# Two aggregation hops rebuilt: compared bf16 rows, three-part picks, results in place, x kept in device memory

### What does this kernel compute?

```python
def _agg(entity_emb, relation_emb, head, tail, relation_type):
    n_entities = entity_emb.shape[0]
    head_emb = entity_emb[head]
    tail_emb = entity_emb[tail]
    rel_emb = relation_emb[relation_type]
    ricci = _l2_normalize(tail_emb + rel_emb)
    hyper_head = expmap0(head_emb)
    hyper_tail = expmap(tail_emb, hyper_head)
    hyper_rel = expmap(rel_emb, hyper_head)
    res = project(mobius_add(hyper_tail, hyper_rel))
    res = logmap(res, hyper_head) + ricci * 1e-07
    res = jax.nn.relu(res)
    sums = jnp.zeros((n_entities, res.shape[-1]), res.dtype).at[head].add(res)
    counts = jnp.zeros((n_entities,), res.dtype).at[head].add(1.0)
    return sums / jnp.clip(counts, 1.0, None)[:, None]
...
for _ in range(N_HOPS):
    e = _agg(e, relation_emb, head, tail, relation_type)
    e = _l2_normalize(e)
    entity_res_emb = RES_LAMBDA * entity_res_emb + e
...
x = _layernorm(x + entity_res_emb)
```

### What was edited?

The transposed one-hots are no longer made on TensorE. Once, the lane and relation numbers of all slots are transposed and stored in device memory as two bf16 rows. For each half block a DMA broadcasts 2048 numbers of them to 128 (lanes) and 96 (relations) partitions, and VectorE compares them in place with the partition's number. The node table is split into three bf16 parts that add up to the float32 value, and a pick is three bf16 matmuls that add up in PSUM; the relation table's three parts lie on 96 partitions, so that one bf16 matmul picks a relation. The one-hots for the sums stay float32, are made in the same block that uses them, and have one buffer in place of two; their comparison reads the row of lane numbers from PSUM. The scalar steps act on 32 tiles at once in place of two halves that alternate. The scaled vectors overwrite the picked and gathered ones, and `v1` is gone. x is stored, its SBUF space serves as the running result, and it is loaded again for the last normalization. The scratch space of the software DMA queue is set to 8192 bytes.

The diff, cut to its core:

```diff
--- before.py
+++ after.py
@@ -35,6 +35,8 @@
 RB = 4
 TW = 104
 T_REL, T_SQ, T_ALPHA, T_P2, T_S, T_NORM, T_USED = 64, 96, 97, 98, 99, 100, 101
+T_PICK = T_S + 1
+AHEAD = 8
 LN_EPS = 1e-5
 TINY = 1e-15
 TANH_ONE = 7.99881172180175781
...
+            ch.do(dve.tensor_copy(parts[:, :, 0, :], tab[:, :, 0:T_PICK]))
+            ch.do(dve.tensor_tensor(rest[:, :, :], tab[:, :, 0:T_PICK], parts[:, :, 0, :], ALU.subtract))
+            ch.do(dve.tensor_copy(parts[:, :, 1, :], rest[:, :, :]))
+            ch.do(dve.tensor_tensor(parts[:, :, 2, :], rest[:, :, :], parts[:, :, 1, :], ALU.subtract))
...
+def rows_phase(nc, g, rel_tab, rel_parts, lane_rel, rows_l, rows_r, x_kept):
...
+        @block.tensor
+        def _(pe):
+            for k, name in enumerate(("lane_b", "rel_b")):
+                for c in range(n):
+                    ins = pe.transpose(p_rows[k][:, c, :], g[name][:, c * P:(c + 1) * P], g["ident_b"][:, :])
+                ins.then_inc(turned, 1)
...
+            ch.do(dve.tensor_copy(rel_parts[0:NREL3, :], rel_tab[:, :]))
+            ch.do(dve.tensor_tensor(rest[:, :], rel_tab[:, :], rel_parts[0:NREL3, :], ALU.subtract))
+            ch.do(dve.tensor_copy(part[0][:, :], rest[:, :]))
+            ch.do(dve.tensor_tensor(part[1][:, :], rest[:, :], part[0][:, :], ALU.subtract))
+            dve.sem_inc(split, 1)
+            for k in range(2):
+                dve.wait_ge(turned, k + 1)
+                ch.do(dve.tensor_copy(stage[k][:, :, :], p_rows[k][:, :, :]))
+                dve.sem_inc(staged, 1)
...
+        @block.sync
+        def _(sp):
+            store_nodes(sp, x_kept, g["x"], D, stored)
+            sp.wait_ge(split, 1)
+            for k in range(2):
+                sp.dma_start(rel_parts[(k + 1) * NREL3:(k + 2) * NREL3, :], part[k][:, :]).then_inc(stored, 16)
+            for k, rows in enumerate((rows_l, rows_r)):
+                sp.wait_ge(staged, k + 1)
+                sp.dma_start(rows.rearrange("o (c p e) -> (o p) c e", p=P, e=P), stage[k][:, :, :]).then_inc(stored, 16)
+            sp.wait_ge(stored, 96)
+
...
+def hop_phase(nc, g, parts, rel_parts, lane_rel, rows_l, rows_r, table, acc, tag):
...
+        SPAN = BT * P
         idx = [sb(f"h_idx{q}" + tag, [P, W], U32) for q in range(2)]
-        hot = [sb(f"h_hot{q}" + tag, [P, W, P]) for q in range(2)]
-        rhot = [sb(f"h_rhot{q}" + tag, [P, W, NREL3], BF16) for q in range(2)]
+        hot = sb("h_hot" + tag, [P, W, P])
+        rhot = sb("h_rhot" + tag, [P, W, NREL3], BF16)
         tg = [sb(f"tail{q}" + tag, [P, W, TW]) for q in range(2)]
-        hg = [sb(f"head{q}" + tag, [P, W, T_USED]) for q in range(2)]
+        hg = [sb(f"head{q}" + tag, [P, W, T_PICK]) for q in range(2)]
         rg = [sb(f"rel{q}" + tag, [P, W, D + 2]) for q in range(2)]
         tr = [sb(f"t_dot_r{q}" + tag, [P, W]) for q in range(2)]
-        hot_t = [sb(f"hot_t{k}" + tag, [P, 4, P]) for k in range(2)]
-        rhot_t = [sb(f"rhot_t{k}" + tag, [NREL3, 4, P]) for k in range(2)]
-        v1, v2 = sb("v1" + tag, [P, W, D]), sb("v2" + tag, [P, BT, D])
+        hot_t = [sb(f"hot_t{h}" + tag, [P, BT, P], BF16) for h in range(2)]
+        rhot_t = [sb(f"rhot_t{h}" + tag, [3 * NREL3, BT, P], BF16) for h in range(2)]
+        v2 = sb("v2" + tag, [P, BT, D])
         sc = sb("sc" + tag, [P, 38, W])
-        p_turn = [ps(f"h_turn{k}" + tag, [P, 4, P]) for k in range(2)]
-        p_rturn = ps("h_rturn" + tag, [NREL3, 4, P], BF16)
         p_head = [ps(f"h_head{k}" + tag, [P, 4, P]) for k in range(2)]
-        p_rel = ps("h_rel" + tag, [P, 4, P])
+        p_rel = [ps(f"h_rel{k}" + tag, [P, 4, P]) for k in range(2)]
         p_sum = ps("h_sum" + tag, [P, 2 * BG, D])
+        p_row = ps("h_row" + tag, [P, 512])
         gathered = [sem(f"h_gathered{q}" + tag) for q in range(2)]
-        both = shared(g, ["h_" + n for n in ("hot_done", "turned", "kept", "picked", "taken", "sum_done", "tails_used", "turn",
+        rows_in = [sem(f"h_rows_in{h}" + tag) for h in range(2)]
...
+        @block.sync
+        def _(sp):
+            with sp.Fori(0, NW) as b:
+                for h in range(2):
+                    hold(sp, turn, picked, (b * 2 + h) * H + (AHEAD - H))
+                    at = bass.ds((b * 2 + h) * SPAN, SPAN)
+                    sp.dma_start(hot_t[h][:, :, :].rearrange("p t e -> p (t e)"),
+                                 rows_l[:, at].broadcast_to([P, SPAN])).then_inc(rows_in[h], 16)
+                    sp.dma_start(rhot_t[h][:, :, :].rearrange("p t e -> p (t e)"),
+                                 rows_r[:, at].broadcast_to([3 * NREL3, SPAN])).then_inc(rows_in[h], 16)
 
...
 
         @block.tensor
         def _(pe):
-            def turn_quad(b, q, k):
-                hold(pe, turn, kept, b * Q + (k + 1))
-                for j in range(4):
-                    pe.transpose(p_turn[k % 2][:, j, :], hot[q][:, 4 * k + j, :], g["ident"][:, :])
-                hold(pe, turn, kept, b * Q + (k + 2))
-                for j in range(4):
-                    ins = pe.transpose(p_rturn[:, j, :], rhot[q][:, 4 * k + j, :], g["ident_b"][:, :])
-                ins.then_inc(turned, 1)
-
-            def pick(b, q):
-
-                hold(pe, turn, hot_done, b * 2 + 1)
-                turn_quad(b, q, 0)
-                for k in range(Q):
-                    if k + 1 == Q // 2:
-                        hold(pe, turn, hot_done, b * 2 + 2)
-                    if k < Q - 1:
-                        turn_quad(b, q, k + 1)
-                    hold(pe, turn, kept, b * Q + (k + 1 + SEED))
-                    hold(pe, turn, taken, b * Q + (k + 1))
-                    if k % 2 == 0:
-                        chunk = chunks(pe, g["map"][1], b * (2 * BG // PACK) + k // 2)
-                    for m in range(2):
-                        for j in (2 * m, 2 * m + 1):
-                            pe.matmul(p_head[k % 2][:, j, 0:T_USED], hot_t[k % 2][:, j, :],
-                                      tab[:, bass.ds(chunk[2 * (k % 2) + m], 1), 0:T_USED], start=True, stop=True)
-                    for j in range(4):
-                        ins = pe.matmul(p_rel[:, j, 0:D + 2], rhot_t[k % 2][:, j, :], rel_tab[:, :], start=True, stop=True)
-                    ins.then_inc(picked, 1)
+            def pick(b):
+                for h in range(2):
+                    hold(pe, turn, hot_done, b * 2 + (h + 1))
+                    for i in range(H):
+                        k = h * H + i
+                        hold(pe, turn, taken, b * Q + (k + 1))
+                        if k % 2 == 0:
+                            chunk = chunks(pe, g["map"][1], b * (2 * BG // PACK) + k // 2)
+                        for j in range(4):
+                            for part in range(3):
+                                pe.matmul(p_head[k % 2][:, j, 0:T_PICK], hot_t[h][:, 4 * i + j, :],
+                                          parts[:, bass.ds(chunk[2 * (k % 2) + j // 2], 1), part, :], start=(part == 0), stop=(part == 2))
+                        for j in range(4):
+                            ins = pe.matmul(p_rel[k % 2][:, j, 0:D + 2], rhot_t[h][:, 4 * i + j, :], rel_parts[:, :], start=True, stop=True)
+                        ins.then_inc(picked, 1)
 
             def body(b, q, it, left):
                 if left:
-                    pick(b + 1, 1 - q)
+                    pick(b + 1)
                 hold(pe, turn, added, b + 1)
                 for j in range(W):
                     if j % BT == 0:
+                        hold(pe, turn, edge_hot, b * 2 + (j // BT + 1))
                         hold(pe, turn, relu_done, b * 2 + (j // BT + 1))
-                    ins = pe.matmul(p_sum[:, j // 2, :], hot[q][:, j, :], v1[:, j, :], start=(j % 2 == 0), stop=(j % 2 == 1))
+                    ins = pe.matmul(p_sum[:, j // 2, :], hot[:, j, :], hg[q][:, j, 0:D], start=(j % 2 == 0), stop=(j % 2 == 1))
                     if j % BT == BT - 1:
                         ins.then_inc(sum_done, 1)
 
-            pick(0, 0)
+            pe.sem_inc(picked, AHEAD)
+            pe.sem_inc(sum_done, SEED)
+            pick(0)
             all_blocks(pe, NW, body)
 
         NORM, T, INV, A1, A2, HV, VV = 0, 2, 4, 6, 8, 10, 14
 
         @block.scalar
         def _(act):
-            def keep(b, k):
-                hold(act, turn, turned, b * Q + (k + 1))
-                act.activation(hot_t[k % 2][:, :, :], p_turn[k % 2][:, :, :], ACT.Copy).then_inc(copied, 1)
-                act.activation(rhot_t[k % 2][:, :, :], p_rturn[:, :, :], ACT.Copy).then_inc(copied, 1)
-                act.wait_ge(copied, 2)
-                act.sem_clear(copied)
-                act.sem_inc(kept, 1)
-
             def quad(b, q, k):
-
-                if k < Q - 1:
-                    keep(b, k + 1)
-                hold(act, turn, picked, b * Q + (k + 1))
-                act.activation(hg[q][:, 4 * k:4 * k + 4, :], p_head[k % 2][:, :, 0:T_USED], ACT.Copy).then_inc(copied, 1)
```

(237 more changed lines are left out.)

3 lines of the change are left out of this document (2 added, 1 removed).

### What does the profiler show before the change?

How to read it: one execution, slowest core, us unless ns; L and a number is a source line. 1 busy time by engine, 2 the same in 40 slices (tenths; PEclk the granted TensorE clock), 3 DMA queues, 4 the chain that set the end, 5 groups by cost and what they waited for, 6 DMA issues and landing times. The chain is left out here.

```text
span 23036.3 us, 227800 instructions
## 1 busy us (share of the span) xinstructions
PE 13667.7 (59%) x54195; PEld 9627.4 (42%) x54196; DVE 16339.0 (71%) x35518; ACT 3024.6 (13%) x5332; POOL 13004.1 (56%) x12782
## 2 busy tenths in 40 slices
PE   0033334666666666657777433347777776888886
PEld 0033332222222222223333333346666665777775
DVE  8744447999999999987776222247777776777777
ACT  0011110000000000000000000012222222222232
POOL 0188886666666666647665377734444443445443
PEclk9999996555555555558887555555555555555555
DMA  4033331111111111121112011141111111111111
GB/s 177 20 70 69 69 69 30 24 24 24 24 24 24 25 24 24 24 22 29 27 27 20 14 26 26 26 28 24 24 24 24 24 24 23 24 24 24 24 24 21
DMA packets 1053965, 748.37 MB, mean 32 GB/s; under 512 B 759499, under 2 KB 869579, under 8 KB 1053283
## 3 DMA queue, kind: packets, MB, share of 16 engines
q0 software_dynamic: 419904, 437.84, 11.3%
q1 hardware_dynamic: 633504, 305.73, 5.7%
HBM read 534.01 MB, written 204.86 MB: 32 GB/s over the span
## 5 line engine op out<-in xcount | busy, mean ns | idle before, releaser
L734 PE MATMUL p_rad<-w_stack,hid_t 99*128 99x512 bf16 (+1 forms) x6656 | 3082.5, 621 | 1981.5 <-DVEq L824 1070.7
L1343 POOL DMA_INDIRECT tail<-ball,h_idx x3328 | 3628.4, 1090 | 1010.7 <-issue 982.5
L806 DVE TENSOR_REDUCE red<-prod 128x96 f32<-128x1536 f32 x1664 | 2900.5, 1743 | 3.5
L734 PEld LDWEIGHTS p_rad<-w_stack,hid_t 99*128 99x128 bf16 (+1 forms) x6656 | 776.5, 133 | 3927.2 <-issue 3926.0
L335 POOL DMA_INDIRECT rec_a<-rec,slot x1600 | 1987.9, 1242 | 517.5 <-issue 489.1
L690 POOL DMA_INDIRECT rec_b<-l_rcb x1600 | 1918.1, 1199 | 570.8 <-issue 514.4
L1094 POOL DMA_INDIRECT l_xg<-h_tab,l_idx x1664 | 1569.8, 943 | 995.4 <-issue 506.8
L1373 PE MATMUL h_head<-ball_nodes,hot_t 128*128 x6656 | 1685.7, 432 | 721.2 <-issue 587.8
L942 PE MATMUL l_sum<-outer,l_hot 128*128 128x512 f32 x3328 | 1698.0, 675 | 649.9 <-DVEq L987 649.9
L928 POOL DMA_INDIRECT l_xg<-x_tab,l_idx x1664 | 1570.0, 944 | 810.4 <-issue 504.9
L668 POOL DMA_INDIRECT l_xg<-in_x,l_idx x1664 | 1577.6, 948 | 525.2 <-issue 475.4
(11 more groups left out here) (353 smaller groups left out, 23051.0 us busy)
## 6 DMA issues: line engine op xcount, KB each, us to landing
rec_a<-fill SPq DMA_DIRECT2D x128, 728.0 KB, 19.4
l_rec<-rec_a SPq DMA_DIRECT2D x104, 896.0 KB, 4.8
tail<-ball,h_idx POOLq DMA_INDIRECT x3328
t<-in_type SPq DMA_DIRECT2D x100, 500.0 KB
l_xg<-in_x,l_idx POOLq DMA_INDIRECT x1664, 2.4
l_xg<-x_tab,l_idx POOLq DMA_INDIRECT x1664, 2.4
l_xg<-h_tab,l_idx POOLq DMA_INDIRECT x1664, 2.4
rec_a<-rec,slot POOLq DMA_INDIRECT x1600
```

Of the source, the lines that this page charges most:

```text
L734: ins = pe.matmul(p_rad[j % 2][:, h * 512:(h + 1) * 512], hid_t[j // 4 % 2][0:K3 + 3 * (1 - i), j % 4, i, :], w_stack[i][0:K3 + 3 * (1 - i ...
L806: ch.step(dve.tensor_reduce(red[:, j, :], prod[j % 3][:, :, :], AX, ALU.add))
L1343: pool.indirect_dma_start(tg[q][:, j, :], None, table[:, :], bass.IndirectOffsetOnAxis(ap=idx[q][:, j:j + 1], axis=0)).then_inc(gathered[q ...
```

### What were the times without the change?

| | |
|---|---|
| median of 3 runs | 23048.99 us (23044.52 to 23053.49) |
| the profiled execution's own time | 23038.21 us |
| its span | 23036.3 us |
| PE busy over the span | 13667.7 us (59%) |
| DVE busy | 16339.0 us (71%) |
| ACT busy | 3024.6 us (13%) |
| POOL busy | 13004.1 us (56%) |
| 18,000 to 18,400 us (in a hop): PE, DVE, ACT, POOL busy | 320.43, 302.46, 120.39, 185.00 us of 400 |
| granted TensorE clock there | 0.50 |
| DMA share there | 0.10 |

### What did the forecast say?

VectorE was taken to set the pace in the hops; a net 4 to 5.4 us a block, 420 to 560 us over 104 blocks, less about 110 us once, gave 22,690 us, range 22,490 to 22,940.

### What happened to the run time?

Change in run time: -1.2%.

The changed kernel takes 22772.84 us (median of 6 runs, 22763.5 to 22776.29) against 23046.76 us of the kernel before, timed beside it: a ratio of 0.988, 95% interval 0.9867 to 0.9893, 274 us less. The forecast was 22,690 us, 22,490 to 22,940.

The account below looks back on a forecast made before the run.

Parts of the forecast that it names:

- The mechanism that was forecast: In the hops, VectorE's waits for ScalarE, late through TensorE's half-clock transposes and float32 picks, end: 9.8 us a block at stake.
- The waits go: VectorE's three long waits for ScalarE in a block: 7.3 us gone, plus about 1.2 us of the third.
- The four new compares: VectorE's path in each block: four compares of 2048 bf16 elements add 2.5 to 4.2 us.
- Whole-width scalar steps: VectorE's 94 dependent scalar steps a block: slightly costlier than pairs of halves, some 1.5 us a block.
- Small gaps around the compares: VectorE's block, around the two float32 compares moved into waits: some 0.9 us of gaps gone.
- The work done once: Outside the blocks: three-part table split, stored rows and x's round trip add about 110 us once.
- The feared way to a slower kernel: VectorE's block: compares at float32 rate, 9.2 us, plus waits for row broadcasts; near 23,250 us; chance of slower 0.09.

### Why was the prediction right?

The forecast was a gain of some 360 us, the measured gain is 274 us, inside the range given. The kernel before took 23046.76 us, the changed one 22772.84 us. The mechanism that was forecast is the one that the runs show; two smaller terms of the sum failed, and errors in the other direction hid a part of them.

**The main cause** of the gain is the end of VectorE's waits for ScalarE, and those waits came from TensorE's slow float32 picks. In the kernel before VectorE, which sets the pace of a hop, waited 5.9 us a block before the roots, 2.5 us at the logarithm and 1.1 us at the tanh, because ScalarE serves the picks and these requests in one order and each of its quads waited 3.2 us for TensorE. With bf16 matmuls for the picks as the only edit to the kernel before (same matmul count for the heads as in the change, tables rounded; a quad of TensorE fell from 5.7 to 3.2 us) the kernel took 22430.69 us, 617 us less. The other way round, with two idle copies a quad on ScalarE and 40 idle transposes that bring a quad of TensorE in the changed kernel from 1.7 back to 5.8 us, 8.0 us of waits a block came back and the kernel took 23548.02 us; with the same copies and only 14 transposes (3.2 us a quad) it took 22802.81 us.

Point by point, for a block of VectorE (72.09 us before, 68.98 us after):

- *The waits go.* Forecast 8.5 us (7.3 at the first two in program order, tanh and roots, and 1.2 at the third, the logarithm). Measured: from 9.5 us (1.1, 5.9 and 2.5, means over the hops) to 1.0 us. Right. Two things share it. The relief of TensorE took the larger part: with the picks alone made cheaper the three waits fell to 4.1 us. The two float32 compares for the sums, which now run while ScalarE works (the fill), cover what ScalarE needs by itself even when it is free, a table load of 1.28 us and the handovers: with them moved behind the waits the kernel took 22984.21 us, 211 us more, 2.1 us a block.
- *The four new compares cost 2.5 to 4.2 us.* Measured 3.40 us. Right, and almost wholly on the path (3.27 us): without them the kernel took 22423.37 us, 349 us less.
- *Whole-width scalar steps cost 1.5 us more than pairs of halves.* Measured 2.6 us (24.7 against 22.1 us of steps up to the logarithm's use, waits and compares taken out). This term was mis-sized, and it is the larger of the two that failed. It was worked out from the durations of one step (188 and 221 ns), but what counts is the distance from start to start: 0.225 us for a whole step against 0.21 us for a pair of halves, 0.26 against 0.23 us for steps of 64 elements, and for reciprocals 0.59 against 0.48 us and 0.39 against 0.29 us. With the halves put back the kernel took 22541.93 us, 231 us less (2.2 us a block); the other 0.4 us is not explained.
- *Small gaps around the compares go, 0.9 us.* This is the second term that failed. The compares, with their gaps, took 6.7 us before (14.30 less 7.57 us of additions, taken to be as long as after) and 6.6 us after (2.63 + 2.59 + 1.36): 0.1 us. The handovers of 0.2 to 0.3 us stand at their new places too.
- *The work done once adds 110 us.* Measured 34.5 us (20.6 + 7.6 + 6.3). The split of the table into three parts takes 18.8 us of VectorE's time before each hop, but it runs while the table is being stored: VectorE's wait at the start of the second hop fell from 13.8 to 2.2 us.

So 8.5 of waits, 0.1 of gaps and 0.4 of scaling and heads, which nobody had forecast, come to 9.0 us; less 3.4 and 2.6 that leaves 3.0, near the measured 3.1. The forecast had 4 to 5.4, but its own terms (7.3, 1.2 and 0.9 us gained, 2.5 to 4.2 and 1.5 us paid) give 3.7 to 5.4; its lower end was rounded the wrong way. The two errors in the block (1.1 and 0.8 us, some 200 us over 104 blocks) outweigh the 75 us that the work done once came out cheaper and the some 40 us of scaling and heads. That these partly cancelled is luck: the two errors alone would have left a gain of some 160 us.

The feared way to a slower kernel, compares at the float32 rate (9.2 us a block) and waits for the row transfers, did not occur: a compare took 0.74 to 0.79 us, and VectorE waited 5.0 us for rows in 4,000 us.

What was not seen ahead is that the change gives back over half of what its first part earns. Where the gain of 617 us went: the compares take 349 us and the wide steps 231 us, and the fill returns 211 us. Their sum, 369 us, is near the 342 us that lie between the two kernels; the parts need not add up exactly. The transposes and copies that the compares replace had become harmless once the picks were cheap: with them in place VectorE's three waits came to 4.1 us a block, no more than in the changed kernel with the fill moved away (1.4, 1.85 and 1.0 us), which has neither transposes nor those copies. ScalarE's new order, one more quad ahead of the tanh, was not tried by itself. Whether the three-part table, which keeps float32 precision, fits into SBUF beside the two float32 one-hot buffers of the kernel before was not tried; the experiment used a rounded table.

### What carries over to other kernels?

When the engine that sets the pace waits for a helper, look at what the helper waits for, and make that one shorter first; what the fix then adds to the pacing engine is paid, here 3.4 us a block of compares (349 us) against transposes that were no longer in anyone's way. Put independent work of the pacing engine between a request and its answer: even the idle helper needed 1.4 to 1.85 us here for its table load and two handovers. For short dependent steps measure the distance from start to start, not the length of one, before replacing two interleaved chains by one that is twice as wide.

### What did the runs show of the hardware?

- Two interleaved half-width chains of dependent steps beat one of full width on VectorE, with twice the instructions: every 0.21 us a pair of 128x16 steps, against 0.225 us for a 128x32 step. Four 128x32 copies without a wait between them, 0.18 to 0.19 us long, started every 0.10 us. The Trainium skill ("VectorE: DVE Perf Modes", the section on rules for kernel authors) advises to minimize the number of chained operations and not the semaphores. By that advice the wide steps should have won; the kernel with halves was 231 us faster, and the measurement decides. The same page ("The DRAIN you can't avoid") says that the next operation does not start until the pipeline is empty, and adds that one which is not held starts earlier; the four copies agree with what it adds.
- More idle work on TensorE raised its granted clock. In the same stretch of the first hop it was 0.50 (the lower of the two levels, 1.2 GHz, throughout) in the changed kernel with TensorE busy for 728.74 of 2000 us, and 0.50 in the kernel before with 1589.82 us. In the two kernels with idle float32 transposes the two levels mixed to 0.68 with 1049.16 us and 0.80 with 1499.09 us. The busy share alone does not order these. An experiment that adds load to TensorE has to be read by what a piece of work then took: 14 transposes a quad, meant as 3.9 us, took 2.1.
- GpSimd's gather instructions became shorter, 1090 ns before and 991 ns after on average, with twice the DMA traffic (24 and 52 GB/s). With only the picks of the kernel before made cheaper they took 1088 ns, in the changed kernel with the halves put back 992 ns, so neither the bf16 picks nor the width of VectorE's steps did it. It was off the path, and no run isolates the cause.
